# A transformer layer with gated feed-forward on one core: zero-padded queries and a rebuilt opening

**Trace summary.** The page is one execution under the profiler, slowest core; times in us unless marked ns, Lnnn a source line. Parts: engine busy times, 40 slices in busy tenths (PEclk is TensorE's granted clock), DMA queues, the critical chain, the costliest instruction groups (busy, mean ns, idle before and its releaser), DMA issues.

```text
span 1212.9 us, 21563 instructions
## 1 busy us (share of the span) xinstructions
PE 1115.3 (92%) x7538; PEld 852.9 (70%) x7538; DVE 634.8 (52%) x1979; ACT 720.7 (59%) x1780; POOL 456.6 (38%) x646
## 2 busy tenths in 40 slices
PE   4465879999999999999999999999999999999998
PEld 1333566777867787677867788677877788777887
DVE  3254535754556545654556545665556544554422
ACT  1256745865656844856657745757557655856422
POOL 5131132722444333624525324624427223324433
PEclk9676789999999999999999999999999999999999
DMA  8797476555447255564546463565356454531540
GB/s 246 249 346 230 133 219 188 176 167 147 159 140 242 78 168 160 164 199 122 169 128 218 131 168 129 175 208 139 110 169 201 129 157 143 149 109 54 174 139 18
DMA packets 157470, 198.54 MB, mean 164 GB/s; under 512 B 7601, under 2 KB 116401, under 8 KB 157361
## 3 DMA queue, kind: packets, MB, share of 16 engines
q1 hardware_dynamic: 157360, 197.13, 53.2%
HBM read 155.16 MB, written 49.28 MB: 169 GB/s over the span
## 4 chain that ended last, share of the span: by engine, by line
PE 85%; SPq 5%; DVE 3%; ACT 2%; issue 2%; DMA 2%; POOL 1%; POOLq 0%; ACTq 0%; DVEq 0%
PE bank L671 41%; PE bank L642 10%; PE bank L695 5%; PE bank L584 5%; PE bank L553 4%; PE bank L541 4%; PE bank L491 4%; PE bank L561 3%; PE bank L607 2%; PE bank L515 2%; DMA qk_scratch<-split 2%; SPq L317 1%; SPq L332 1%; SPq L351 1%; PE bank L597 1%
## 5 line engine op out<-in xcount | busy, mean ns | idle before, releaser
L813 ACT ACTIVATE Sm<-Sm,smin 128x260 f32<-128x260 f32 (+2 forms) x512 | 241.4, 473 | 217.5 <-DVE smin L995 217.0
L671 PE MATMUL bank<-b_hi,W 128*128 128x512 f32 x512 | 222.4, 434 | 0.2 <-POOL b_lo L1227 0.2
L671 PE MATMUL bank<-a_hi,W 128*128 128x512 f32 x512 | 215.1, 420 | 1.1 <-DVE a_act L1070 1.1
L671 PE MATMUL bank<-b_lo,W 128*128 128x512 f32 x512 | 201.4, 393 | 0.0
L671 PE MATMUL bank<-a_lo,W 128*128 128x512 f32 x512 | 200.7, 392 | 0.0
L1046 DVE TENSOR_SCALAR a_sum<-bank,scales 128x512 f32<-128x512 f32 x64 | 48.1, 751 | 166.8 <-PE bank L671 166.8
L642 PE MATMUL bank<-x_hi,W 128*128 128x256 f32 x512 | 127.0, 289 | 7.0 <-issue 7.0
L642 PE MATMUL bank<-x_lo,W 128*128 128x256 f32 x512 | 125.4, 286 | 0.0
L1236 POOL TENSOR_TENSOR a_lo<-a_act,a_hi 128x256 fp32r<-128x256 f32 x128 | 94.0, 737 | 83.3 <-ACT a_hi L864 83.3
L995 DVE CUSTOM_DVE_ANT_0 Sm<-bank,msk,gmin 128x256 f32<-128x256 f32 x256 | 108.4, 480 | 16.6 <-PE bank L541 16.6
L671 PEld LDWEIGHTS bank<-b_hi,W 128*128 128x128 f32 x512 | 96.2, 188 | 28.7 <-issue 7.1
(11 more groups left out here) (106 smaller groups left out, 2229.1 us busy)
## 6 DMA issues: line engine op xcount, KB each, us to landing
W<-w_scratch SPq DMA_DIRECT2D x176, 512.0 KB, 3.9
qk_scratch<-split SPq DMA_DIRECT2D x128, 256.0 KB
Qs<-qk_scratch SPq DMA_DIRECT2D x64, 256.0 KB, 5.2
Ks<-qk_scratch SPq DMA_DIRECT2D x64, 256.0 KB, 5.4
w_scratch<-in_ffn_w SPq DMA_DIRECT2D x22, 512.0 KB, 7.0
x_in<-in_x SPq DMA_DIRECT2D x8, 512.0 KB, 7.4
x<-in_x SPq DMA_DIRECT2D x8, 512.0 KB, 4.1
stage_a<-in_ffn_w SPq DMA_DIRECT2D x8, 512.0 KB, 8.0
```

The lines of the kernel that those rows point to most:

```text
L671: mm = nc.tensor.matmul(bank[n % 2][:, :], lhsT.bitcast(F32) if general else lhsT, rhs, start=(kk == 0 and part == 0), stop=(kk == NH - 1 ...
L813: ex = nc.scalar.activation(row, row, ACT.Exp, bias=smin[:, r, c:c + 1], scale=-1.0, accum_out=rowsum[:, i % 2, col:col + 1])
```

**Old kernel.**

| what | value |
|---|---|
| median of 3 runs | 1212.31 us (1211.03 to 1213.5) |
| profiled execution | 1214.82 us |
| its span | 1212.9 us |
| TensorE busy | 1115.3 us, 92% |
| ScalarE, VectorE, GpSimd busy | 720.7 us, 634.8 us, 456.6 us |
| DMA traffic | 198.54 MB, mean 164 GB/s |
| chain that ended last | TensorE 85%, sync queue 5%, VectorE 3% |

**Task.**

```python
x = x + out_w @ attn(layernorm(x))        # mask: (same block of 64 | global | |i-j| <= 128) & j <= i
# feed-forward, tlin(x, w, s) = (x @ w.T) * s
h = silu(tlin(n, w1_w, w1_s)) * tlin(n, w2_w, w2_s)     # n = layernorm(x), 256 -> 1024
h = gelu(tlin(h, h1_w, h1_s)); h = gelu(tlin(h, h2_w, h2_s))   # 1024 -> 1024, twice
y = x + tlin(h, w3_w, w3_s)               # 1024 -> 256
```

**Patch.** Queries are kept for one tile at a time, in two copies per pair of heads: copy 0 has the first head's 64 rows and zeros in the other 64, copy 1 the reverse, and a score matmul takes all 128 rows. Queries are loaded in halves of a tile after the scores that used the place before; the keys of a batch come in two loads.

In the opening, the eight chunks that fill the slots first are read to a staging area in SBUF and copied to the slots by GpSimd; six more are staged behind them, all ahead of the first saves of the split. The other eight are read into the staging area during batch 0's attention. ScalarE looks at the first fourteen chunks around the projections, VectorE ORs the eight late ones and ScalarE sums that once. The DRAM copies are written during batch 0's attention, after it, and (of the chunks placed first) in round 0. The first projections of queries and keys go to four banks instead of one, and the values' projection comes ahead of the global scores.

The diff, cut to its core (semaphore declarations and counts of weight waits are left out):

```diff
 FIRST = {0: H1_AT, 1: H1_AT + 1, 2: UP_AT, 3: UP_AT + 1, 4: UP_AT + 2, 5: UP_AT + 3, 6: H1_AT + 6, 7: H1_AT + 7}
-STAGED = [n for n in range(CHUNKS) if n not in FIRST.values()]
-CHECKS = CHUNKS // 2
-CHECK_AT = 4
+OTHERS = [n for n in range(CHUNKS) if n not in FIRST.values()]
+EARLY = 6
+CHECKS = (SLOTS + EARLY) // 2
 DOWN_BANKS = (2, 3, 0, 1)
...
-BEFORE = ("t0", "t1", "qk0", "qk1", "qk2", "qk3", "gs", "vg")
+BEFORE = ("t0", "t1", "gs", "vg")
 ROUND = ("t0", "t1", "qk0", "qk1", "qk2", "qk3", "o0", "gs", "o1", "pg0", "o2", "n0", "pg1", "n1", "n2", "o3",
...
-                    for t in range(NT):
-                        sp.wait_ge(stacked[t], 16 * LOADS * (b - 1))
+                    if kind:
+                        sp.wait_ge(k_stacked[f], 16 * (b - 1))
+                    else:
+                        sp.wait_ge(q_stacked[f], 32 * NT * (b - 1))
                 rows = qk_scratch[b % 2][f][kind].rearrange("s (e a d) c -> a s e d c", e=2, a=PARTS)
...
-            def load_stacks(b, t):
+            def load_queries(b, t, f):
                 if t == 0:
-                    for f in range(NF):
-                        for kind in range(2):
-                            sp.wait_ge(split_saved[f][kind], 16 * SAVES * (b + 1))
-                    wait(sp, s_done, HALVES * b)
-                if t >= 2:
-                    sp.wait_ge(s_done, HALVES * b + 2 * GROUPS * (t - 1))
-                cols = slice(t * P, (t + 1) * P)
+                    sp.wait_ge(split_saved[f][0], 16 * SAVES * (b + 1))
+                used = UNITS * b + GROUPS * (t - 1) + GROUPS // NF * (f + 1)
+                wait(sp, s_done, 2 * used)
+                pairs = slice(f * PAIRS // NF, (f + 1) * PAIRS // NF)
+                for half in range(2):
+                    rows = slice(half * PARTS * HD, (half + 1) * PARTS * HD)
+                    sp.dma_start(Qs[rows, pairs, half, :].bitcast(F32),
+                                 qk_scratch[b % 2][f][0].rearrange("s p c -> p s c")[rows, :, t * P:(t + 1) * P])\
+                        .then_inc(q_stacked[f], 16)
+            def load_keys(b, f):
+                sp.wait_ge(split_saved[f][1], 16 * SAVES * (b + 1))
+                wait(sp, s_done, HALVES * b)
+                sp.dma_start(Ks[:, f * PAIRS // NF:(f + 1) * PAIRS // NF, :].bitcast(F32),
+                             qk_scratch[b % 2][f][1].rearrange("s p c -> p s c")).then_inc(k_stacked[f], 16)
+            def load_first_stacks(b):
                 for f in range(NF):
-                    pairs = slice(f * PAIRS // NF, (f + 1) * PAIRS // NF)
-                    for kind, dst in enumerate((Qs[:, pairs, t % 2, :], Ks[:, pairs, cols])):
-                        sp.dma_start(dst.bitcast(F32),
-                                     qk_scratch[b % 2][f][kind].rearrange("s p c -> p s c")[:, :, cols])\
-                            .then_inc(stacked[t], 16)
+                    load_queries(b, 0, f)
+                    load_keys(b, f)
...
-            def stage_weights(n):
-                for j in (2 * n, 2 * n + 1):
-                    dst = stage_a[:, j, :] if j < 8 else stage_b[:, j - 8, :]
-                    src = chunk_of_weights(STAGED[j])
-                    sp.dma_start(dst.rearrange("p (k o) -> p k o", o=src.shape[2]), src)\
-                        .then_inc(stage_loaded[n], 16)
+            def stage_weights(j):
+                src = chunk_of_weights(FIRST[j] if j < SLOTS else OTHERS[j - SLOTS])
+                dst = stage_a[:, j, :] if j < SLOTS else stage_b[:, j - SLOTS, :]
+                sp.dma_start(dst.rearrange("p (k o) -> p k o", o=src.shape[2]), src).then_inc(stage_loaded[j // 2], 16)
+            def stage_late(j):
+                sp.wait_ge(low_summed, j // 2 + 1)
+                sp.wait_ge(w_placed, j + 1)
+                src = chunk_of_weights(OTHERS[EARLY + j])
+                sp.dma_start(stage_a[:, j, :].rearrange("p (k o) -> p k o", o=src.shape[2]), src)\
+                    .then_inc(late_loaded[j], 16)
...
                 for n in range(UNITS):
+                    if has_a(r) and n % 2 and n < LATER:
+                        load_queries(r + 1, n // GROUPS + 1, n % GROUPS // 2)
                     if r >= 0:
...
                                 load_weights(H1_AT + n - NH, n - NH)
-                    if has_a(r):
-                        if n == 3:
-                            load_stacks(r + 1, 2)
-                        if n == 7:
-                            load_stacks(r + 1, 3)
+                    if r == -1:
+                        if n < SLOTS:
+                            stage_late(n)
+                        elif n < SLOTS + 4:
+                            save_weights(OTHERS[n - SLOTS])
+                    if r == 0 and 4 <= n < 4 + SLOTS:
+                        save_weights(FIRST[n - 4])
                     if has_q(r):
...
                 if has_q(r):
-                    load_stacks(r + 2, 0)
-                    load_stacks(r + 2, 1)
+                    load_first_stacks(r + 2)
...
             sp.dma_start(qkv_w[:, :, :], qkvT).then_inc(qkv_loaded, 16)
-            sp.dma_start(cos_sin[:, :, :], rope).then_inc(attn_loaded, 16)
+            sp.dma_start(cos_sin[:, :, :], rope).then_inc(rope_loaded, 16)
+            for j in range(SLOTS):
+                stage_weights(j)
             sp.dma_start(msk[:, :, :], mask).then_inc(attn_loaded, 16)
...
             sp.dma_start(s3[:, :], s3row.broadcast_to([P, EMB])).then_inc(attn_loaded, 16)
-            load_x1(0)
-            for n in range(3):
-                stage_weights(n)
+            for j in range(SLOTS, SLOTS + EARLY):
+                stage_weights(j)
             for f in range(NF):
...
                     save_split(0, f, kind)
+            load_first_stacks(0)
             load_x(1)
-            load_stacks(0, 0)
-            load_stacks(0, 1)
-            for slot in range(SLOTS):
-                save_weights(FIRST[slot])
-            for n in range(3, len(STAGED) // 2):
-                stage_weights(n)
-            for slot in range(SLOTS):
-                load_weights(FIRST[slot], slot)
+            load_x1(0)
             beside_attention(-1)
-            for n in STAGED:
+            for n in OTHERS[4:]:
                 save_weights(n)
...
                 for kk in range(NF):
-                    mm = nc.tensor.matmul(MISC[:, :], qkv_w[:, kk, col:col + P], xnT[:, kk, :],
+                    mm = nc.tensor.matmul(qk_bank(b, n)[:, :], qkv_w[:, kk, col:col + P], xnT[:, kk, :],
                                           start=(kk == 0), stop=(kk == NF - 1))
...
                 i, g = n // GROUPS, n % GROUPS
-                if g == 0:
-                    pe.wait_ge(stacked[i], 16 * LOADS * (a + 1))
+                if g % 2 == 0:
+                    pe.wait_ge(q_stacked[g // 2], 32 * (NT * a + i + 1))
+                    if i == 0:
+                        pe.wait_ge(k_stacked[g // 2], 16 * (a + 1))
+                if a == 0 and n == 0:
+                    pe.wait_ge(q_zeroed, 2)
                 if n:
...
                     pe.wait_ge(mul_done, GATED * a)
+                else:
+                    pe.wait_ge(rot_done, 2 * NF)
                 lo = 0 if i else P
...
                     for c2 in range(2):
-                        rows = slice(half * PARTS * HD, (half + 1) * PARTS * HD)
                         pair = g * UH // 2 + c2
                         mm = nc.tensor.matmul(bank[2 + half][:, c2 * KEYS + lo:(c2 + 1) * KEYS],
-                                              Qs[rows, pair, i % 2, :],
-                                              Ks[rows, pair, i * P + lo - P:(i + 1) * P], start=True, stop=True)
+                                              Qs[:, pair, half, :],
+                                              Ks[:, pair, i * P + lo - P:(i + 1) * P], start=True, stop=True)
                     mm.then_inc(s_done, 1)
...
                 if half == 0 and m % 2 == 0:
-                    pe.wait_ge(w_loaded[slot], 16 * (3 * r + 1))
+                    if r:
+                        pe.wait_ge(w_loaded[slot], 16 * 3 * r)
+                    elif m == 0:
+                        pe.wait_ge(w_placed, SLOTS)
                 cols = slice(half * HALF, (half + 1) * HALF)
...
                 qk_projection(-2, n)
-            pe.wait_ge(attn_loaded, 16 * N_CONST)
+            v_projection(-2)
             global_scores(-2)
-            v_projection(-2)
+            values_of_first(-2)
             beside_attention(-1, False)
...
-                if n < SLOTS // 2:
-                    for slot in (2 * n, 2 * n + 1):
-                        act.wait_ge(w_loaded[slot], 16)
-                    chunk = W[:, 2 * n:2 * n + 2, :]
+                if n < CHECKS:
+                    act.wait_ge(stage_loaded[n], 32)
+                    words = stage_a[:, 2 * n:2 * n + 2, :] if n < SLOTS // 2 else stage_b[:, 2 * n - SLOTS:2 * n - SLOTS + 2, :]
```

(96 more changed lines are left out.)

**Forecast.** TensorE was taken to bound the steady rounds, and in the opening to wait for transfers the sync queue issues in order. Terms: 1212 - 15 (opening) - 17 (rounds) = 1180 us, range 1163 to 1196.

**Outcome.** New time over old: 0.9842, so faster.

| what | before | after |
|---|---|---|
| median | 1212.9 us (1211.03 to 1214.2, 4 runs) | 1193.68 us (1192.69 to 1195.61, 4 runs) |
| ratio, 95% interval | | 0.9842 (0.9829 to 0.9854) |
| span of the profiled execution | 1212.9 us | 1192.3 us |
| first gated tile starts | 163.37 us | 156.82 us |

A forecast was written before the change was run, and what follows sets the result against it.

The forecast's parts named there:

- The rounds' term: Steady rounds: padded queries save most of 0.2 us at the change from half-height to full matmuls, 0.15 x 112 = 17 us.
- the slow quarter behind the scores: Rounds: a step's first quarter, behind the 64-row scores, takes 1.12 us; the three that follow take 0.92 each.
- the 25 us for the opening's second stop: Opening: copies and reloads leave the stack loads, all keys come at once; most of the stop goes, 25 us with what starves behind.
- second wait for keys: Opening: TensorE idles some 13 us more for keys before the third tile; most of that stop should go.
- The other term: Opening: eight more staged chunks precede the first saves, which move from 21.65 to near 34 us; scores' pipeline about 10 us later.
- three steps to land: Query loads: with one buffer, queries still have three steps to arrive, so no wait was expected there.

**Why the prediction was right in direction and range, and too large.**

The change was forecast to save 32 us, 15 in the opening and 17 in the rounds, ending at 1180 us with a range of 1163 to 1196. It ended at 1193.68 us, near the top of the range, 19.2 us faster (ratio 0.9842, 0.9829 to 0.9854). In the traces 13.9 us came from the rounds and 6.7 us from the opening; by the medians the opening's share is 5.3.

**The main cause: the score matmuls no longer change height (the rows that a matmul takes: 64 before, 128 now and in the feed-forward).** With queries padded to 128 rows, the weight load of a score matmul starts while the matmul ahead of it runs, and so does that of the full matmul that follows. Before, both started only with their own matmul. At one border the last matmul ahead, the four scores and the first matmul behind took 0.32 + 0.43 + 0.34 us; now they take 0.24 + 0.46 + 0.23. Over the rounds that is 13.9 us in 112 units (a unit is four score matmuls), 0.124 us each. With the padding alone undone the kernel took 1208.34 us and the rounds 958.69 us between two marks (the same run of gated tiles in the first and the last round) that lie 958.25 us apart before and 944.36 after, so nothing else in the change made the rounds shorter. The Trainium skill says in TensorEngine Tiling (Array Packing), Key Properties, that a change of tiling mode, not just of tile, drains TensorE, and that different tiles can load weights and multiply in parallel. This case agrees with both: with heights that alternate within a unit, four changes took 0.79 us more than none, and with all four scores on one and the same 64 rows two changes took 0.39 more, 0.20 us each; and those scores on the same rows took 0.66 us a unit where scores on both halves, two on each, took 0.43. So the two changes of the kernel before cost 0.39 us at a border, 0.23 of it was hidden by the overlap, and padding saves the 0.16 that is left.

**The rounds' term, 0.15 us in 112 units or 17 us, was right in mechanism and a fifth too large.** The forecast read the price off one sign, the slow quarter behind the scores, 1.12 us against 0.92. The way in costs as well (0.08 us), but four full-height scores take slightly longer than four half-height ones, and not every unit has the same neighbours. Across 112 units it came to 0.124 us.

**The step that failed is the 25 us for the opening's second stop.** The forecast had TensorE's second wait for keys, some 13 us before the third tile, go, with 25 us in all for what starves behind it. The wait went, but from the scores of the eighth unit to those of the tenth, around that stop, the kernel before takes 110.01 - 76.82 = 33.19 us and the kernel after 104.56 - 87.60 = 16.96: 16.2 us, not 25. From the first scores to the first gated tile it is 163.37 - 52.79 = 110.58 us before and 156.82 - 59.58 = 97.24 after, a gain of 13.3 us, since 4.0 us are lost between the first and the eighth unit and 3.6 between the tenth and the fourteenth, where waits stand that the forecast put at nothing, and 4.7 are gained from there on. That last gain goes with the granted clock, which the forecast did not look at: between the fourteenth unit and the end of the opening's matmuls it is 0.78 before (0.50 from 129 to 142 us) and 0.97 after, and the 202 matmuls there keep TensorE busy for 26.48 and 21.16 us. Why the clock fell there in the one and not in the other stays open. The other term was near: the first scores, forecast 10 us later behind fourteen staged chunks, came 6.8 us later. The saves began at 28.92 us, not 34: eight chunks took 12.32 us to issue and six more 9.65, where the forecast had scaled from 12.60 us for six.

**Queries in one buffer were said to have three steps to land, with no wait.** That held in the rounds, where the profile has no wait of TensorE for queries. It did not in the opening, where there is no feed-forward work to fill a step: query loads of 8.43 and 6.36 us stand in the chain ahead of scores, and TensorE idles 0.67 and 3.29 us for them. With a second buffer for the first batch alone the kernel took 1189.72 us and its first gated tile started at 153.03 instead of 156.82.

**Two more waits were not seen.** The input of the second batch was moved behind the first query and key loads, and TensorE waited 6.16 us for what depends on it, instead of 2.68; with the load put ahead of them again the first gated tile started at 153.19 us and the kernel took 1191.09, though the interval of that time overlaps the changed kernel's. And the chunks staged during the first batch's attention share the sync queue with loads and saves and take VectorE 9.7 us; with them left out the kernel took 1188.96 us and the first gated tile started at 151.27. So the opening's missing gain is shared among several waits, most of them for one sync queue and its transfers. How the three add up stays open, as does how much of each is the wait and how much the granted clock, and so does which part of the 6.7 us each piece of the new opening earned; the opening as a whole, with the padding undone, is worth 4.5 us (ratio 0.9967, 0.9952 to 0.9983).

**What to carry to other kernels.**

Where small matmuls of half the array's height stand between full-height ones, look at when the weight loads start: if a load starts with its own matmul on both sides of the group, padding with zeros to full height can be faster, and the rows at the border price it. Padding gives up the overlap of different row halves (0.23 us a unit here), and that has to be subtracted first; where the small matmuls stand alone, which no run here tried, only that loss may be left. When a stop in an ordered DMA queue is taken away, count the bytes and issues that the same queue must still carry up to the same point, and reread every buffer's slack there by the length of a step in that stage, not in the steady one.

**What the runs showed of the hardware.**

A change of height cost about 0.2 us wherever it stood. From the start of the last matmul ahead of a unit's scores to that of the second behind them took 0.93 us with no change, 1.32 us with two (all four scores on the same 64 rows) and 1.72 us with four (heights that alternate within the unit, a kernel of 1286.9 us). The price is not all at the way in and out: with half-height scores these take only 0.08 and 0.11 us longer than between full matmuls, and the rest lies within the unit.

Half-height matmuls on different row halves run side by side: four, two on each half, took 0.43 us with their loads, against 0.66 us on the same rows. By the trace's single records of the kernel before they start in pairs, at 264.63 and 264.64, then at 264.85 and 264.86, although the kernel issues both scores of one half ahead of those of the other. And the zeros cost next to nothing: four 128-row score matmuls take 0.46 us, 0.03 more.
